# A fused gated cross-attention and mixture-of-experts kernel: order of the first-round weight copies, filler matmuls, and where the router's gates are computed

## What was changed

ScalarE and VectorE have their part of the first round reordered. ScalarE copies `wkv`, then makes the normalised input `xn`, then copies `wq`; the tanh gates, `wfc` and `wr` follow ahead of slot 7, and the two 1 MB halves of `we` follow slots 8 and 13. VectorE makes the low parts of `wfc` and `wr` after slot 6 and those of `we` after slots 10 and 14. TensorE gets filler matmuls in the first round, whose result nobody reads: six after slot 7, and four ahead of each of the four transposes of probabilities and behind the last. In the second round (no `m`) VectorE makes the statistics and the shift of layer norm 1 ahead of `o_part` and `residual`. In every round with a `p` the gates are computed in two parts: six steps in slot 13, ahead of `pT_part(f, 0)`, and the two steps that apply the capacity in slot 14, where all eight stood.

```diff
--- before.py
+++ after.py
@@ -604,7 +604,7 @@
                                                scale=gate[:, m.parity, t, e:e + 1])
                 ins.then_inc(a_ready.sem, 1)
 
-            def slot(k, m, p, f):
+            def slot(k, m, p, f, xn_made=False):
 
                 if k == 0 and p:
                     o_part(p, 1)
@@ -615,7 +615,8 @@
                         experts(m, k)
                 if k == 3:
                     if f:
-                        ln1(f)
+                        if not xn_made:
+                            ln1(f)
                         kv(f, 0)
                     if m:
                         experts(m, k)
@@ -678,13 +679,16 @@
             def fill():
                 for f, p in ((Pair(0, 0), None), (Pair(0, 1), Pair(0, 0))):
                     for k in range(SLOTS):
-                        slot(k, None, p, f)
-                        if k == 2 and p is None:
-                            weights_hi(range(UNGATED))
+                        if k == 3 and p is None:
+                            weights_hi([0])
+                            ln1(f)
+                            weights_hi([1])
+                        if k == 6 and p is None:
                             gates()
                             weights_hi(range(UNGATED, FRONT_WEIGHTS))
-                        if k in (7, 8) and p is None:
-                            weights_hi([FRONT_WEIGHTS + k - 7])
+                        slot(k, None, p, f, p is None)
+                        if k in (8, 13) and p is None:
+                            weights_hi([FRONT_WEIGHTS + (k == 13)])
 
             def step(m, p, f, ahead):
                 for k in range(SLOTS):
@@ -906,15 +910,19 @@
                 did(nc.vector.tensor_tensor(g_part[:, 1], mask[:, 1], bc(w_top[:, 1]), ALU.mult))
                 dve.wait_ge(gate_chain.sem, gate_chain.at(p, 5))
                 did(nc.vector.tensor_tensor(g_all[:], g_part[:, 0], g_part[:, 1], ALU.add))
+
+            def kept_gates(p):
+
                 dve.wait_ge(gate_chain.sem, gate_chain.at(p, 6))
                 dve.wait_ge(pos_done.sem, pos_done.at(p))
                 dve.wait_ge(v_added.sem, v_added.before(p, 2))
                 dve.wait_ge(a_ready.sem, a_ready.before(p, 2))
                 for b in range(BP):
-                    did(nc.vector.scalar_tensor_tensor(
+                    nc.vector.scalar_tensor_tensor(
                         out=gate[:, p.parity, b * SUB:(b + 1) * SUB],
                         in0=pos_ps.rearrange("p (s b e) -> p b s e", s=SUB, b=BP)[:, b], scalar=float(CAP),
-                        in1=g_all[:, b * SUB:(b + 1) * SUB], op0=ALU.is_lt, op1=ALU.mult))
+                        in1=g_all[:, b * SUB:(b + 1) * SUB], op0=ALU.is_lt, op1=ALU.mult
+                    ).then_inc(gate_chain.sem, 1)
 
             def experts(m, c):
                 t, ep = c // (E // 2), c % (E // 2)
@@ -936,18 +944,22 @@
             def slot(k, m, p, f):
 
                 if k == 0:
+                    if f and not m:
+                        ln1(f)
                     if p:
                         o_part(p, 1)
                     if m:
                         experts(m, k)
-                    if f:
+                    if f and m:
                         ln1(f)
                 if k == 1 and f:
                     ctx_lo(f)
                 if k == 2:
+                    if f and not m:
+                        ln1_shift(f)
                     if p:
                         residual(p, 0)
-                    if f:
+                    if f and m:
                         ln1_shift(f)
                     if p:
                         residual(p, 1)
@@ -1009,12 +1021,15 @@
                         experts(m, k)
                     if f:
                         inverse(f, 3)
-                if k == 13 and f:
-                    pT_part(f, 0)
-                    pT_part(f, 1)
+                if k == 13:
+                    if p:
+                        gates(p)
+                    if f:
+                        pT_part(f, 0)
+                        pT_part(f, 1)
                 if k == 14:
                     if p:
-                        gates(p)
+                        kept_gates(p)
                     if f:
                         pT_part(f, 2)
                         pT_part(f, 3)
@@ -1029,10 +1044,13 @@
                         slot(k, None, p, f)
                         if k == 2 and p is None:
                             weights_lo(range(UNGATED))
+                        if k == 6 and p is None:
                             gated_constants()
                             weights_lo(range(UNGATED, FRONT_WEIGHTS))
-                        if k in (8, 12) and p is None:
-                            weights_lo([FRONT_WEIGHTS + (k == 12)])
+                        if k == 10 and p is None:
+                            weights_lo([FRONT_WEIGHTS])
+                        if k == 14 and p is None:
+                            weights_lo([FRONT_WEIGHTS + 1])
 
             def step(m, p, f, ahead):
                 for k in range(SLOTS):
@@ -1044,6 +1062,11 @@
         @block.tensor
         def _(pe):
             pe.wait_ge(const_ready, 4 + E + 3)
+
+            def keep_busy(n):
+
+                for _ in range(n):
+                    pe.matmul(bkM[0][:], wkv[:, 0, 0, 0:P], wkv[:, 0, 0], start=True, stop=True)
 
             def moe(m, c):
                 t, ep = c // (E // 2), c % (E // 2)
@@ -1184,9 +1207,9 @@
                 pe.matmul(pos_ps[:, BP * E:], upto[:], mk[:, 0], start=True, stop=False)
                 pe.matmul(pos_ps[:, BP * E:], before[:], mk[:, 1], start=False, stop=True).then_inc(pos_done.sem, 1)
 
-            def slot(k, m, p, f):
-
-
+            def slot(k, m, p, f, first_round=False):
+
+                gaps = 4 if first_round else 0
                 if m:
                     moe(m, k)
                 if k == 0 and f:
@@ -1226,10 +1249,10 @@
                     if p:
                         positions(p)
                     if f:
-                        p_transpose(f, 0)
-                        p_transpose(f, 1)
-                        p_transpose(f, 2)
-                        p_transpose(f, 3)
+                        for t in range(T):
+                            keep_busy(gaps)
+                            p_transpose(f, t)
+                        keep_busy(gaps)
                 if k == 14 and f:
                     attend(f, 0, 0, p)
                 if k == 15 and f:
@@ -1249,7 +1272,9 @@
                             pe.wait_ge(setup_v, SETUP_V)
                         if k == 0 and p:
                             pe.wait_ge(stage_used, FRONT_WEIGHTS)
-                        slot(k, None, p, f)
+                        slot(k, None, p, f, p is None)
+                        if k == 7 and p is None:
+                            keep_busy(6)
 
             def step(m, p, f, ahead):
                 for k in range(SLOTS):
```

## What the kernel has to compute

```python
x = x + tanh(g_xattn[0]) * xattn(layernorm(x), ctx)     # x (64, 256, 256), ctx (64, 77, 256), float32
x = x + tanh(g_ffn[0]) * moe(layernorm(x))

def xattn(q_input, kv_input):        # 4 heads of 64
    q = q_input @ Wq;  k, v = split(kv_input @ Wkv, 2)
    q, k = rms_norm(q, qn_w), rms_norm(k, kn_w)          # over each head
    attn = softmax(einsum("bqhd,bkhd->bhqk", q, k) / 8)
    return einsum("bhqk,bkhd->bqhd", attn, v) @ Wfc + fc_b

def moe(x):                          # 8 experts, top 2, capacity 97 per sequence
    top_vals, top_idx = top_k(x @ Wr.T, 2)
    w = softmax(top_vals)
    keep = position_of_token_in_its_expert < 97          # else the term is 0
    return sum over k of w[k] * keep[k] * (x @ We[top_idx[k]])
```

## The kernel as it stood

| What | Value |
|---|---|
| time, median of 3 | 1478.52 us |
| the profiled execution's own time | 1477.74 us |
| its span | 1476.0 us |
| PE busy | 1423.3 us (96%) |
| DVE busy | 1067.4 us (72%) |
| ACT busy | 899.1 us (61%) |
| POOL busy | 765.6 us (52%) |
| PE busy, from 273 to 1140 us | 854.50 of 867 us, granted clock 1.00 |
| PE busy and granted clock, 20 to 30 us | 7.50 us, 0.64 |
| the same, 30 to 40 us | 6.21 us, 0.50 |
| the same, 40 to 50 us | 8.88 us, 0.50 |
| the same, 50 to 60 us | 7.88 us, 1.00 |
| the same, 60 to 70 us | 9.27 us, 0.68 |
| the same, 70 to 80 us | 7.34 us, 0.50 |
| first expert product starts at | 83.78 us |

### One profiled run, no edit

How to read it: one execution, slowest core, us unless ns; L and a number is a source line. 1 busy time by engine, 2 the same in 40 slices (tenths; PEclk the granted TensorE clock), 3 DMA queues, 4 the chain that set the end, 5 groups by cost and what they waited for, 6 DMA issues and landing times. The chain is left out here.

```text
span 1476.0 us, 26805 instructions
## 1 busy us (share of the span) xinstructions
PE 1423.3 (96%) x8320; PEld 1188.8 (81%) x8320; DVE 1067.4 (72%) x3085; ACT 899.1 (61%) x2536; POOL 765.6 (52%) x915
## 2 busy tenths in 40 slices
PE   5899999999999999999999999999999999999998
PEld 4678888888888888888888888888888888888876
DVE  5667777777777777777777777777777777777763
ACT  6456566666566566566566666566566566566552
POOL 3335555445555545555545555545564545554544
PEclk8699999999999999999999999999999999999999
DMA  4001000101000001000000000000000010000000
GB/s 145 19 1 34 34 29 13 34 27 34 33 21 22 33 27 34 34 15 27 27 34 34 34 11 31 27 34 34 34 8 34 27 34 34 34 8 34 8 22 22
DMA packets 29071, 43.62 MB, mean 30 GB/s; under 512 B 4672, under 2 KB 12288, under 8 KB 28928
## 3 DMA queue, kind: packets, MB, share of 16 engines
q1 hardware_dynamic: 28928, 41.90, 8.3%
HBM read 25.11 MB, written 16.78 MB: 28 GB/s over the span
## 5 line engine op out<-in xcount | busy, mean ns | idle before, releaser
L305 PE MATMUL bkM<-we,x2T 128*128 128x512 f32 x3072 | 784.2, 398 | 1.3 <-DVE acc_v L932 1.0
L305 PEld LDWEIGHTS bkM<-we,x2T 128*128 128x128 f32 x3072 | 554.6, 188 | 127.3 <-ACT a_out L602 9.1
L602 ACT ACTIVATE a_out<-bkM,gate 128x256 f32<-128x256 f32 x512 | 215.5, 476 | 158.7 <-PE bkM L305 158.6
L446 POOL TENSOR_TENSOR a_sum<-a_sum,a_out 128x256 f32<-128x256 f32 x256 | 189.2, 739 | 84.5 <-ACT a_out L602 52.2
L932 DVE SCALAR_TENSOR_TENSOR acc_v<-bkM,gate,acc_v 128x256 f32<-128x256 f32 x384 | 185.5, 483 | 50.1 <-PE bkM L305 40.5
L402 POOL TENSOR_TENSOR rstd<-ve,minus_half 128x4 f32<-128x4 f32 x64 | 64.8, 1012 | 243.1 <-DVE ve L739 243.1
L402 POOL TENSOR_TENSOR q_r<-q_ve,minus_half 128x16 f32<-128x16 f32 x32 | 93.2, 2911 | 132.2 <-DVE q_ve L815 132.2
L433 POOL TENSOR_TENSOR probs<-probs,p_inv 128x308 f32<-128x308 f32 x128 | 91.7, 716 | 84.2 <-DVE p_inv L830 84.2
L402 POOL TENSOR_TENSOR k_r<-k_ve,minus_half 77x8 f32<-77x8 f32 x32 | 52.3, 1633 | 140.3 <-DVE k_ve L788 140.3
L513 ACT ACTIVATE xn<-x_sb,shift,rstd 128x256 f32<-128x256 f32 x128 | 66.5, 590 | 80.3 <-DVE shift L748 80.3
L451 POOL TENSOR_TENSOR y<-a_sum,acc_v 128x256 f32<-128x256 f32 x128 | 94.3, 737 | 17.3 <-issue 0.4
(11 more groups left out here) (162 smaller groups left out, 2789.4 us busy)
## 6 DMA issues: line engine op xcount, KB each, us to landing
x_sb<-in_x SPq DMA_DIRECT2D x32, 512.0 KB, 3.7
out<-y SPq DMA_DIRECT2D x64, 256.0 KB, 2.0
ctx_sb<-in_ctx SPq DMA_DIRECT2D x32, 154.0 KB
stage<-in_L_ffn_We SPq DMA_DIRECT2D x2, 1024.0 KB, 9.0
stage<-in_L_xattn_Wkv SPq DMA_DIRECT2D x1, 512.0 KB, 6.4
stage<-in_L_xattn_Wq SPq DMA_DIRECT2D x1, 256.0 KB, 6.6
stage<-in_L_xattn_Wfc SPq DMA_DIRECT2D x1, 256.0 KB, 4.1
bias_bc<-in_L_xattn_fc_b SPq DMA_DIRECT2D x1, 128.0 KB, 5.3
```

Of the source, the lines that this page charges most:

```text
L305: mm = nc.tensor.matmul(out, l, r, start=(i == 0), stop=(i == len(terms) - 1))
L446: nc.gpsimd.tensor_tensor(a, o[:, 0] if i == 1 else a, o[:, i], ALU.add).then_inc(a_summed.sem, 1)
L602: ins = nc.scalar.activation(a_out[:, t % 2, (e // 4) * 2 + i], bkM[1][:, i * D:(i + 1) * D], ACT.Copy, scale=gate[:, m.parity, t, e:e + 1])
```

## Measured

The edit saved 1.3% of the run time.

The changed kernel takes 1460.04 us (median of 4 runs, 1458.01 to 1461.28) against 1478.69 us for the kernel before (4 runs, 1478.26 to 1481.61): a ratio of 0.9868, 95% interval 0.985 to 0.9886, so 18.7 us less. The forecast was 1459 us. The profiled execution, the fastest of the four, took 1458.01 us, its span is 1456.3 us.

The account below looks back on a forecast made before the run. The prediction took TensorE to bound the steady rounds, with one regular wait, for the low part of pT. From 1478.5 us it took 16 us for the steady rounds and 3.5 us for the filling rounds: 1459 us, range 1452 to 1467 us.

Parts of the forecast that it names:

- The steady term: Steady rounds: moving six gate steps ahead of the pT parts clears TensorE's wait, 0.55 us a round times 30, 16 us less.
- The filling term: Both filling rounds: reordered ScalarE and VectorE work, earlier layer norm 1 and TensorE fillers together give 3.5 us less.
- That part of the forecast: First round: with VectorE's 2.32 us we operation moved later, the chain of pT parts and last normalisation ends about 3 us earlier.
- the border to the second round: Between filling rounds: layer norm 1 of round two earlier by 1 to 2 us, against we copies given no number.
- A second step: First round: making xn ahead of the weights gives about 1 us.
- The fillers: First round, TensorE: 26 fillers, about 0.26 us each, cost nothing at full clock; at half clock they take most gain back.
- The strongest way to the other side: Gate steps delay the first attend 0.7 us or more a round, half-clock fillers add 3 us: 1482 us; slower, chance 0.03.

## Review

### Why the prediction was right

**The cause of the gain is the place of the gate computation on VectorE, in every steady round.** The kernel is bound by TensorE there, and TensorE's only regular wait was for the low part of the transposed probabilities, 20.2 us in 30 rounds, because eight small gate steps stood between the second and the third of the four VectorE operations that make that low part. With six of them moved ahead of the first part, and nothing else changed, the kernel took 1460.98 us where the kernel before took 1480.37 us on that chip (ratio 0.9873); with everything else changed and the gates left in place it took 1479.16 us (ratio 0.9999). The whole change has a ratio of 0.9868.

The stretch from the start of the first output tile's last addition to that of the last one, taken from each trace, leaves the filling rounds out and shows the same with little scatter:

| Kernel | First `y` to last `y`, us | Length, us |
|---|---|---|
| before | 101.8 to 1472.7 | 1370.9 |
| only the filling rounds changed | 103.5 to 1475.3 | 1371.8 |
| the whole change | 99.2 to 1453.0 | 1353.8 |
| the whole change, second profile | 101.1 to 1455.1 | 1354.0 |
| only the gates in two parts | 102.2 to 1456.5 | 1354.3 |
| the whole change without fillers | 104.2 to 1458.5 | 1354.3 |
| all gates behind the last part | 102.5 to 1453.0 | 1350.5 |
| the whole change, second `we` copy later | 102.7 to 1457.0 | 1354.3 |

1370.9 - 1353.8 = 17.1 us, or 0.57 us for each of the 30 rounds that had the wait.

**The steady term: forecast 16 us, measured 17.1 us; the mechanism was right, and the size came out by two errors that cancel.** I took a wait of 0.67 us less a delay of 0 to 0.2 us of the first attention product, 0.55 us net a round. By the starts of TensorE's products, which are safer than an idle time taken from modelled matmul ends, the wait cost 0.93 us in the round read (4.36 us became 3.43 us). The first attention product came 0.27 us later (1.74 us behind its expert product and not 1.47 us) and the expert product after it 0.35 us later (2.52 us and not 2.17 us), since the six steps took 1.85 us and not the 1.5 us that I read from their old place: one of them, `g_part`, took 0.71 us beside GpSimd's addition where it had taken 0.19 us. So both terms were too small by about the same, and that the net came out right, 0.58 us in that round and 0.57 us on average, is in part luck. That the moved steps pay for their place is confirmed by the kernel with all eight steps behind the last part: its first attention product is not late at all, and its steady stretch is another 3.3 us shorter (1350.5 against 1353.8 us).

**That the gain comes from clearing the place, and not from gates that are ready earlier, was shown** by that same kernel: with the gates computed later than in any other, it took 1457.85 us, ratio 0.9854.

**The filling term: forecast 3.5 us less; not confirmed.** Alone, the changes of the two filling rounds gave a ratio of 0.9999 (0.9989 to 1.0009), at most 1.6 us, so the forecast 3.5 us is outside that interval. Together with the gates the two measurements of the whole change, 0.9868 and 0.9856, stand 0.7 and 2.5 us below the gates alone (0.9873), inside intervals of about 0.0015 to 0.0019 either way. TensorE's starts in every trace show where the gain went (us):

| Kernel | First score product | Context of round two | First `fc` product | First expert product |
|---|---|---|---|---|
| before | 26.02 | 45.24 | 46.85 | 83.78 |
| only the gates in two parts | 24.55 | 43.77 | 45.38 | 82.71 |
| all gates behind the last part | 26.77 | 46.57 | 48.18 | 84.39 |
| the whole change | 24.14 | 40.76 | 45.61 | 81.14 |
| the whole change, second profile | 27.14 | 42.85 | 47.71 | 83.01 |
| only the filling rounds changed | 27.21 | 42.86 | 47.77 | 84.35 |
| the whole change without fillers | 26.40 | 43.77 | 47.53 | 84.77 |
| second `we` copy later | 27.43 | 43.08 | 45.73 | 83.26 |

From the first score product to the context, the old order takes 19.2 to 19.8 us, the new one 17.4 us without fillers and 15.7 to 16.6 us with them. That part of the forecast was right: the first round does get about 3 us shorter there. The step that failed is the border to the second round, where I set the copies of the expert weights (`we`) against other gains and gave them no number. From the context to `fc` the old order takes 1.61 us and the new one 4.85 to 4.91 us, as the 2.34 us copy and layer norm 1 now delay the low part of the attention output, so 3.2 us are lost; from the score product to `fc` it is 20.6 to 21.5 us with the change and 20.8 to 21.4 us without it. A second step failed too: I counted 1 us for making the normalised input ahead of the weights. The first product with `wq` does start earlier (15.6 to 16.7 us, against 16.8 to 18.6 us), but the first score product is not earlier in any clear way. The whole time was forecast within about 1 us because a steady term 1 us too small stood beside a filling term that was too large, which is luck as well.

**The fillers did not cost nothing.** I took 0.26 us for each of the 26 filler matmuls at the full clock, in time in which TensorE waits. In the first profile of the changed kernel the first six took 1.80 us, the next eight ran at the half level (1.99 and 2.03 us for four each) and the last twelve at the full one (1.17 or 1.18 us for four). In its second profile the first six ran at the half level (2.91 us) and the other twenty at the full one. Beside the kernel without fillers, which transposes the first probabilities at the same time (32.16 and 32.15 us), this second profile starts its first attention product 1.83 us later (39.92 against 38.09 us): the fillers stood partly in TensorE's way. The full clock gave more back (12 matmuls of the attention took 1.58 us instead of 2.76 us), so the context came 0.92 us earlier, and the wait at the border took that away again: `fc` started at 47.71 us with fillers and at 47.53 us without. By the times the fillers do earn something: without them the kernel took 1464.04 us (ratio 0.9895, against 0.9868 and 0.9856 with them), 3 us more than the 1460.98 us of the gates alone on the same chip. So the new order by itself costs time and the fillers earn about that much back; in the two traces compared here, the 1.76 us between the first expert products (83.01 and 84.77 us) arises at the end of the second round, where the clock was at the full level only in the kernel with fillers (1.00 against 0.62 from 80 to 90 us).

**What stays open** is whether the whole filling term is nothing or some 2 us. The first `y` came at 101.8 to 102.5 us in the three traces with the old order and at 99.2 to 103.5 us in the four with the new order and fillers. Two things scatter. One is the start-up: kernels whose code is the same there began the first score product at 24.55, 26.02 and 26.77 us. The other is the second round, which from `fc` to the first expert product took between 35.3 and 37.5 us; it was longest where the clock was still at the half level at its end. Moving the second copy of the expert weights into the second round halved the 4.43 us wait but left the time where it was (0.986 against 0.9856), since the second round then took 37.5 us and ran for longer at the half clock (granted clock 0.69 against 1.00 from 80 to 90 us). Why the clock comes back earlier in one kernel than in another was not tested.

The strongest way to the other side, that the moved steps, stretched by GpSimd's operations, delay the first attention product by as much as the second had waited, came true for about a third: 0.35 us lost against 0.93 us won.

### What to carry to other kernels

When the bounding engine waits a little in every round for one operation, look at what its producer does just before, and ask which of those steps nobody needs yet; moving small steps behind the urgent ones beat moving them ahead (1350.5 against 1353.8 us for the steady rounds). Size such a wait by the distance between starts of the bounding engine's own instructions, in the kernel with and without it. A gain in a stage that runs once is easily lost at the next border: give the border a number of its own. A gain of 3 us there cannot be seen in the whole time beside a start-up that differs by 2 us from one execution to the next, so measure it between two instructions of the trace that leave the start-up out.

### What the runs showed of the hardware

Small VectorE operations are not always small. The second `g_part` step, which reads `mask` and `w_top` from SBUF, took 0.191 to 0.194 us in every round at its old place. At its new one it took 0.703 to 0.711 us in all 30 steady rounds, with the same shape. In the rows shown it starts at 425.80 us and ends at 426.51 us, and GpSimd's `a_sum` addition runs from 425.70 to 426.45 us; in each of the 30 rounds the addition had begun just before the step, and the step ended 0.04 to 0.06 us after it. In the two rounds in which no addition had begun, one filling and one at the end, the same step in the same kernel took 0.19 us, with GpSimd idle beside it:

```profile
75.65 0.19 DVE L910 TENSOR_TENSOR g_part<-mask,w_top 128x32 f32<-128x32 f32 x1
...
1425.64 0.19 DVE L910 TENSOR_TENSOR g_part<-mask,w_top 128x32 f32<-128x32 f32 x1
...
1425.85 0.74 POOL L446 TENSOR_TENSOR a_sum<-a_out 128x256 f32<-128x256 f32 x1 [0.26 <-ACT a_out L602]
1425.87 0.77 DVE L912 TENSOR_TENSOR g_all<-g_part 128x32 f32<-128x32 f32 x1
```

There the next step, `g_all`, met the addition and took 0.77 us, where it takes 0.19 us in the steady rounds. The Trainium skill, "SBUF — State Buffer", section "Who interferes with whom", says that a VectorE instruction with two SBUF inputs contends with a GpSimd instruction that reads SBUF, and calls this an exclusive lock; the trace agrees, since the VectorE step does not end before the addition has. No run here moved GpSimd's addition away on purpose.

The granted clock of the filling rounds settles differently from kernel to kernel: from 80 to 90 us, around the first expert product, it was 0.96 before, 1.00 in the changed kernel, 0.71 with the gates in two parts alone and 0.62 without the fillers, and the first expert product took 1.54 us in the first two and 2.76 us in the last two.
